# Squared relu attention: scores and value sums in turns of four, finished sums turned a unit later

### What is the reference?

```python
def _L2_attn_ref(residual, w_fc, w_proj, ln_g, ln_b):
    x = _layernorm(residual, ln_g, ln_b)
    q = x.reshape(Bx, Tx, QH, D).transpose(0, 2, 1, 3)
    k = w_fc.reshape(-1, D)
    v = w_proj.T.reshape(-1, D)
    scores = jnp.einsum('bhtd,sd->bhts', q, k)
    p = jnp.square(jax.nn.relu(scores))
    out = jnp.einsum('bhts,sd->bhtd', p, v)
    out = out.transpose(0, 2, 1, 3).reshape(Bx, Tx, Cx)
    return residual + out

x = x + _L2_attn_ref(_layernorm(x, axis=-1), ...)
```

### Which lines change?

Scores and value sums of a unit are issued in two quads: four scores of unit v, four sums of unit v-1, four scores, four sums. The four banks of the scores are the same for every quad. The turn of a finished sum, which stood right behind its last product, now stands behind the first four scores of the unit that comes next; VectorE's addition to x, and the next norm's moments with it, move between the two fours of evictions. ScalarE scales the z of a group in the middle of the unit before the one that turns it, and the next norm's part on ScalarE comes a unit later. No operation is added or taken away.

```diff
--- before.py
+++ after.py
@@ -2452,12 +2452,15 @@
         self.units = [(g, pair, half) for g in range(GROUPS) for pair in range(self.QH // 2) for half in range(2)]
         self.score_use, self.sum_use, self.turn_use = [], [], []
         for v in range(len(self.units) + 1):
-            if v < len(self.units):
-                self.score_use.append([u.add("dve", at=(MT * v + m) % 4) for m in range(MT)])
+            self.score_use.append([])
+            for quad in range(2):
+                if v < len(self.units):
+                    self.score_use[v] += [u.add("dve", at=m) for m in range(4)]
+                if quad == 0 and v >= 3 and v % 2:
+                    self.turn_use.append(u.add("dve", at=6 + (v - 3) // 2 % 2))
             if v and v % 2 == 0:
-                n = v // 2 - 1
-                self.sum_use.append(u.add("act", at=4 + n % 2))
-                self.turn_use.append(u.add("dve", at=6 + n % 2))
+                self.sum_use.append(u.add("act", at=4 + (v // 2 - 1) % 2))
+        self.turn_use.append(u.add("dve", at=6 + (v // 2 - 1) % 2))
         u.close()
         self.squared = k.counter("squares_written", "act").reserve(MT * len(self.units))
         self.halved = k.counter("values_summed", "pe").reserve(len(self.units) // 2)
@@ -2466,13 +2469,10 @@
     def weights_read(self, v):
         return self.uses.filled(self.sum_use[v // 2]) if v % 2 else (self.halved, v // 2 + 1)
 
-    def pe_score(self, v):
+    def pe_score(self, v, quad):
         k, nc, pe, use = self.k, self.k.nc, self.k.pe, self.uses
         g, pair, half = self.units[v]
-        self.norm.pe_zT(min(GROUPS - 1, (v + 1) // 2))
-        for mark in self.norm.zT_in(g):
-            pe.wait_ge(*mark)
-        for j in range(self.MT // 2):
+        for j in (2 * quad, 2 * quad + 1):
             m, us = self.MT // 2 * half + j, self.score_use[v][2 * j:2 * j + 2]
             banks = [use.take(u) for u in us]
             for n, u in enumerate(us):
@@ -2480,75 +2480,97 @@
                 nc.tensor.matmul(banks[n], self.keys[rows, n, P * m:P * m + P], k.zT[rows, pair, 512 * g:512 * g + 512],
                                  start=True, stop=True).then_inc(use.fills(u), 1)
 
-    def pe_total(self, v):
-        k, nc, pe, use = self.k, self.k.nc, self.k.pe, self.uses
-        (g, pair, half), n = self.units[v], v // 2
-        u = self.sum_use[n]
-        bank = use.bank(u) if half else use.take(u)
-        for j in range(self.MT // 2):
+    def pe_total(self, v, quad):
+        nc, pe, use = self.k.nc, self.k.pe, self.uses
+        half, u = self.units[v][2], self.sum_use[v // 2]
+        bank = use.bank(u) if half or quad else use.take(u)
+        for j in (2 * quad, 2 * quad + 1):
             m = self.MT // 2 * half + j
             pe.wait_ge(self.squared, self.MT * v + 2 * j + 2)
             for head in range(2):
                 cols = slice(64 * head, 64 * head + 64)
                 mm = nc.tensor.matmul(bank[cols, :], self.values[:, head, m, cols], self.weights[v % 3][:, 2 * j + head, :],
                                       start=(m == 0), stop=(m == self.MT - 1))
-        mm.then_inc(use.fills(u) if half else self.halved.up(), 1)
-        if half:
-            pe.wait_ge(*use.emptied(u))
-            bank = use.take(self.turn_use[n])
-            for j in range(4):
-                tr = nc.tensor.transpose(bank[:, P * j:P * j + P], self.outT[n % 4][:, P * j:P * j + P], k.ident)
-            tr.then_inc(use.fills(self.turn_use[n]), 1)
-            if pair:
-                self.next.norm.pe_final(g)
+        if quad:
+            mm.then_inc(use.fills(u) if half else self.halved.up(), 1)
+
+    def pe_turn(self, n):
+        k, nc, use = self.k, self.k.nc, self.uses
+        k.pe.wait_ge(*use.emptied(self.sum_use[n]))
+        bank = use.take(self.turn_use[n])
+        for j in range(4):
+            tr = nc.tensor.transpose(bank[:, P * j:P * j + P], self.outT[n % 4][:, P * j:P * j + P], k.ident)
+        tr.then_inc(use.fills(self.turn_use[n]), 1)
+        if n % 2:
+            self.next.norm.pe_final(n // 2)
 
     def pe(self):
         self.k.pe.wait_ge(self.fetch.loaded)
-        for v in range(len(self.units) + 1):
-            if v < len(self.units):
-                self.pe_score(v)
-            if v:
-                self.pe_total(v - 1)
+        U = len(self.units)
+        for v in range(U + 1):
+            if v < U:
+                self.norm.pe_zT(min(GROUPS - 1, (v + 1) // 2))
+                for mark in self.norm.zT_in(self.units[v][0]):
+                    self.k.pe.wait_ge(*mark)
+            for quad in range(2):
+                if v < U:
+                    self.pe_score(v, quad)
+                if quad == 0 and v >= 3 and v % 2:
+                    self.pe_turn((v - 3) // 2)
+                if v:
+                    self.pe_total(v - 1, quad)
+        self.pe_turn(U // 2 - 1)
+
+    def act_copy_sums(self, n):
+        k, act, use, u = self.k, self.k.act, self.uses, self.sum_use[n]
+        act.wait_ge(*use.filled(u))
+        if n >= 4:
+            act.wait_ge(*use.filled(self.turn_use[n - 4]))
+        k.nc.scalar.copy(self.outT[n % 4], use.bank(u)).then_inc(use.empties(u), 1)
 
     def act(self):
         k, nc, act, use = self.k, self.k.nc, self.k.act, self.uses
-        for v in range(len(self.units) + 1):
-            if v < len(self.units):
+        U = len(self.units)
+        for v in range(U + 1):
+            if v < U:
                 self.norm.act_zT(min(GROUPS - 1, (v + 1) // 2))
                 for m, u in enumerate(self.score_use[v]):
+                    if m == 4:
+                        self.norm.act_twice(min(GROUPS - 1, (v + 2) // 2))
                     act.wait_ge(*use.emptied(u))
                     w = self.weights[v % 3][:, m, :]
                     nc.scalar.activation(w, w, ACT.Square).then_inc(self.squared.up(), 1)
             if v and v % 2 == 0:
-                n, u = v // 2 - 1, self.sum_use[v // 2 - 1]
-                act.wait_ge(*use.filled(u))
-                if n >= 4:
-                    act.wait_ge(*use.filled(self.turn_use[n - 4]))
-                nc.scalar.copy(self.outT[n % 4], use.bank(u)).then_inc(use.empties(u), 1)
-                if n % 2:
-                    self.next.norm.act_final(n // 2)
+                self.act_copy_sums(v // 2 - 1)
+            if v >= 5 and v % 4 == 1:
+                self.next.norm.act_final(v // 4 - 1)
+        self.next.norm.act_final(GROUPS - 1)
+
+    def dve_turned(self, n):
+        k, nc, dve, use = self.k, self.k.nc, self.k.dve, self.uses
+        g, u = n // 2, self.turn_use[n]
+        dve.wait_ge(*use.filled(u))
+        dve.wait_ge(self.z_added, g + 1)
+        xs = k.x[:, 4 * g:4 * g + 4, P * (n % 2):P * (n % 2) + P]
+        nc.vector.tensor_tensor(xs, xs, use.bank(u).rearrange("p (j n) -> p j n", j=4),
+                                ALU.add).then_inc(use.empties(u), 1)
+        if n % 2:
+            self.next.norm.dve_final(g, use.emptied(u))
 
     def dve(self):
         k, nc, dve, use = self.k, self.k.nc, self.k.dve, self.uses
-        for v in range(len(self.units) + 1):
-            if v < len(self.units):
-                self.norm.dve_zT(min(GROUPS - 1, (v + 1) // 2))
-                for m, u in enumerate(self.score_use[v]):
-                    dve.wait_ge(*use.filled(u))
-                    if v >= 3:
-                        dve.wait_ge(*self.weights_read(v - 3))
-                    nc.vector.tensor_scalar(self.weights[v % 3][:, m, :], use.bank(u), 0.0, None,
-                                            ALU.max).then_inc(use.empties(u), 1)
-            if v and v % 2 == 0:
-                n = v // 2 - 1
-                g, u = n // 2, self.turn_use[n]
+        U = len(self.units)
+        for v in range(U):
+            self.norm.dve_zT(min(GROUPS - 1, (v + 1) // 2))
+            for m, u in enumerate(self.score_use[v]):
+                if m == 4 and v >= 3 and v % 2:
+                    self.dve_turned((v - 3) // 2)
                 dve.wait_ge(*use.filled(u))
-                dve.wait_ge(self.z_added, g + 1)
-                xs = k.x[:, 4 * g:4 * g + 4, P * (n % 2):P * (n % 2) + P]
-                nc.vector.tensor_tensor(xs, xs, use.bank(u).rearrange("p (j n) -> p j n", j=4),
-                                        ALU.add).then_inc(use.empties(u), 1)
-                if n % 2:
-                    self.next.norm.dve_final(g, use.emptied(u))
+                if v >= 3:
+                    dve.wait_ge(*self.weights_read(v - 3))
+                nc.vector.tensor_scalar(self.weights[v % 3][:, m, :], use.bank(u), 0.0, None,
+                                        ALU.max).then_inc(use.empties(u), 1)
+        self.dve_turned(U // 2 - 1)
 
     def pool(self):
         k, nc, pool = self.k, self.k.nc, self.k.pool
```

### What does the profiler show before the change?

The page is one execution under the profiler, slowest core; times in us unless marked ns, Lnnn a source line. Parts: engine busy times, 40 slices in busy tenths (PEclk is TensorE's granted clock), DMA queues, the critical chain, the costliest instruction groups (busy, mean ns, idle before and its releaser), DMA issues. The chain is left out here.

```text
span 2614.4 us, 34521 instructions
## 1 busy us (share of the span) xinstructions
PE 2346.3 (90%) x13630; PEld 1593.0 (61%) x13630; DVE 1214.6 (46%) x2321; ACT 926.5 (35%) x2502; POOL 571.2 (22%) x587
## 2 busy tenths in 40 slices
PE   6886999998998999787899999699995899989999
PEld 5774777767675665223456656578872478744555
DVE  5763222265787563666334421400006466767442
ACT  2211222242773461554232232122223455434331
POOL 1541222232001011201344420133312100043110
PEclk9987999999999999898899999799997999989999
DMA  5015888740001000200000000322316833210000
GB/s 169 1 33 228 304 304 303 303 154 1 2 2 54 1 1 32 101 1 32 1 1 1 1 1 0 115 74 95 99 45 235 329 144 115 86 28 1 9 9 17
DMA packets 75383, 224.29 MB, mean 86 GB/s; under 512 B 9359, under 2 KB 52757, under 8 KB 65238
## 3 DMA queue, kind: packets, MB, share of 16 engines
q1 hardware_dynamic: 67894, 204.82, 21.5%
q0 software_dynamic: 7328, 17.26, 1.9%
HBM read 178.68 MB, written 45.17 MB: 86 GB/s over the span
## 5 line engine op out<-in xcount | busy, mean ns | idle before, releaser
L221 PE MATMUL psum<-arena 128*128 128x256 f32 (+4 forms) x3716 | 984.6, 422 | 15.9 <-ACT arena L231 3.9
L221 PEld LDWEIGHTS psum<-arena 128*128 128x128 f32 (+1 forms) x3716 | 679.9, 186 | 277.9 <-issue 128.1
L263 POOL TENSOR_SCALAR x_moments<-x_moments 128x4 f32<-128x4 f32 x48 | 12.8, 267 | 867.3 <-DVE x_moments L256 866.9
L1974 DVE TENSOR_REDUCE small<-psum 128x4 f32<-128x1024 f32 (+1 forms) x112 | 137.0, 1223 | 113.8 <-PE psum L1885 65.9
L1244 POOL DMA_INDIRECT l_out<-arena,slot_tables x79 | 78.6, 995 | 407.9 <-ACT arena L1422 234.0
L3610 PE MATMUL psum<-arena 128*128 128x512 bf16 x768 | 166.2, 379 | 0.0
L1947 ACT ACTIVATE arena<-psum,small 128x128 f32<-128x128 f32 (+1 forms) x384 | 148.8, 414 | 48.1 <-DVE small L1974 48.0
L1449 DVE TENSOR_TENSOR arena<-arena,psum 128x352 f32<-128x352 f32 x78 | 40.6, 521 | 253.8 <-ACT arena L1400 253.8
L1985 DVE COPY arena<-psum 128x512 f32<-128x512 f32 x224 | 143.3, 680 | 1.6 <-PE psum L1896 1.5
L1880 PE MATMUL psum<-arena 32*128 32x128 f32 (+1 forms) x1280 | 132.1, 337 | 0.0
L1947 ACT ACTIVATE z<-psum,small 128x128 f32<-128x128 f32 (+1 forms) x256 | 103.8, 426 | 75.1 <-DVE small L1974 75.1
(11 more groups left out here) (361 smaller groups left out, 3485.9 us busy)
## 6 DMA issues: line engine op xcount, KB each, us to landing
arena<-L_ffn_w_in SPq DMA_DIRECT2D x39, 2176.0 KB, 8.7
arena<-L_ffn_W_in SPq DMA_DIRECT2D x16, 1024.0 KB, 7.9
positions<-arena SPq DMA_DIRECT2D x16, 1024.0 KB, 5.2
arena<-positions SPq DMA_DIRECT2D x16, 1024.0 KB, 7.8
arena<-l_out SPq DMA_DIRECT2D x16, 512.0 KB, 8.0
positions<-arena SPq DMA_DIRECT2D x16, 512.0 KB, 4.8
arena<-positions SPq DMA_DIRECT2D x16, 512.0 KB, 8.4
arena<-ctx_in SPq DMA_DIRECT2D x2, 2048.0 KB, 10.5
```

Of the source, the lines that this page charges most:

```text
L221: last = nc.tensor.matmul(out, lhsT, rhs, start=(n == 0), stop=(n == len(pairs) - 1))
L1974: nc.vector.reduce_max(self.minus_top(h), use.bank(u).rearrange("p (h l) -> p h l", l=L), AX_X, negate=True).then_inc(self.topped.up(), 1)
```

### What were the times without the change?

| what | before |
|---|---|
| median of 3 runs | 2623.72 us (2616.61 to 2624.69) |
| the profiled execution | 2614.4 us span, mean granted TensorE clock 0.949 |
| TensorE matmul busy | 2346.3 us, 90% |
| VectorE, ScalarE, GpSimd busy | 1214.6, 926.5, 571.2 us |
| this stage, from its first score matmul to the first matmul of the next stage | 1047.41 to 1216.81 us |
| score matmuls (L2480), value sums (L2493) busy on TensorE | 72.8 us, 58.3 us |
| relu on VectorE (L2540), squares on ScalarE (L2521) busy | 79.7 us, 76.7 us |

### What was predicted before the run?

TensorE, waiting on VectorE's evictions and ScalarE's copies, was taken to set the stage's end. Seven pairs give 21 us, z about 2, new bank waits cost about 4: net 19 us, so 2604.5 us, range 2595 to 2613.

### Did it help?

Faster: a run takes 0.95% less time than it did.

The changed kernel takes 2594.07 us (median of 4 runs, 2592.72 to 2600.58) against 2624.2 us before (4 runs, 2616.61 to 2627.14). The ratio is 0.9905, with a 95% interval of 0.9882 to 0.9927: about 25 us faster, within 19 to 31 us; the two medians differ by 30.1 us. The profiled execution spans 2591.3 us, where the one before spanned 2614.4.

A forecast was written before the change was run, and what follows sets the result against it.

The forecast's parts named there:

- What binds: In this stage: TensorE sets its end by waiting; a pair of units takes 18.21 us, scores five to eight waiting for VectorE.
- Four sums between two fours of scores give VectorE time to empty the banks: At the score banks: evictions of 2.5 us get a period of about 3.5 us, ending waits of 0.6 to 0.7 us.
- The turn finds its copy finished: At the turn of a finished sum: TensorE no longer stands 0.69 us until ScalarE has copied the sum.
- A pair of units at 15.2 us: Two units at 7.0 to 7.3 us of matmuls each, plus 0.66 us for the turn: 3.0 us less per pair.
- The strongest way to the other side: Some 32 more changes between scores and sums each empty TensorE's pipeline for about 0.9 us; kernel ends at 2634 us.
- The wait ahead of the last z group shrinks by about 2 us: Ahead of the last z group's transposes: 4.99 us shrinks by about 2 only, VectorE still writing half of z next unit.
- New bank waits of about 4 us, where VectorE has a turned sum and the next norm's moments between two fours: Between two fours of evictions: VectorE's added work makes TensorE wait for banks, a loss of about 4 us in all.
- 21 us from seven pairs: Across the stage: seven pairs of units at 3.0 us less each; the first pair, tied to the stage's start, gives little.

### Why the kernel became faster, and where the prediction was right and wrong

The main cause: TensorE lost most of its waits in this stage, at unchanged work. The stage shrank from 169.40 to 144.00 us, and the kernel by 0.95%. Two parts of the change carry it, about equally, and share some of it: with the turn moved a unit later, and nothing else, the stage shrank by 15.5 us; with scores and sums in turns of four, and nothing else, by 13.45 us; with both, by 22.9 us. Scaling z ahead adds 2.5 us to both. The order in which they are added matters: with eight scores and eight sums in turn as before, the later turn and the z ahead together shrank the stage by 22.06 us, and the turns of four added 3.34 us to that.

**What binds: right.** The prediction said that TensorE sets the stage's end by standing still. Its idle time ahead of scores, turns and z transposes fell from 30.0 to 10.0 us (18.0, 5.5 and 6.5 to 5.4, 0.7 and 3.9), while VectorE and ScalarE were busy as long as before, within a microsecond over the whole kernel.

**Four sums between two fours of scores give VectorE time to empty the banks: right.** With this alone a unit without a turn fell from 8.43 to 7.57 us, and the recurring wait of 0.61 us was gone. The Trainium skill, on its page Perfetto Trace Analysis, section Optimization Strategy, says that one gap repeating on an engine that should be saturated can mean too little SBUF or PSUM for the next tile. The trace before agrees, with 0.61 us in 11 of the 16 units behind four full banks. The number of banks did not have to change: work that needs none of them was moved into the gap.

**The turn finds its copy finished: right.** The 0.69 us wait ahead of every turn but the last is gone from the trace, and with the later turn alone a pair of units took 16.87 us instead of 18.21. The gain of 1.34 us is twofold: the 0.69 us of waiting for the copy, and some 0.65 us of the four transposes themselves, which now stand in the gap ahead of the second four scores, so that a unit with a turn takes 8.43 us like one without.

**A pair of units at 15.2 us: too low.** It took 15.73 us, a gain of 2.48 and not 3.0 us. The term that was mis-sized is the change between scores and sums, for whose overlapping ends the prediction took off too much. With scores and sums in turns of two, and no wait for an engine anywhere, a unit rose from 7.57 to 8.28 us for four more changes: 0.20 us for a change to sums and 0.15 us back. By these prices a unit with one change each way would take 7.23 us (eight scores and eight sums at 0.43 us each, and 0.35), which lies within the prediction's 7.0 to 7.3 us; the two changes that the turns of four add, 0.35 us per unit, are what it left out. The strongest way to the other side put 0.9 us on each added change, a price that no run shows; the changes cost a fifth of that. The Trainium skill, on its page TensorEngine Tiling (Array Packing), section Tiling Modes, says that changing the tiling mode drains TensorE. The trace agrees as far as it goes: scores are 64*128 and sums 128*64 in its rows, and a change costs these 0.15 to 0.20 us. That draining is what costs them, no run here shows by itself.

**The wait ahead of the last z group shrinks by about 2 us: a little too small.** z is the normalised input that the scores need. The wait fell from 4.99 to 2.23 us, and half of that z is still written at the head of the next unit, as the prediction said: ScalarE's scaling waits 2.81 us for it. The two units there took 20.68 us instead of 26.32, 5.64 less, of which 2.48 is what a plain pair gained; 3.2 us are left for z. That includes the next norm's first moments, which stood ahead of VectorE's half of z before and now come behind it.

**New bank waits of about 4 us, where VectorE has a turned sum and the next norm's moments between two fours: wrong, and this is the step that failed.** None of that size came. Before, that work already stood ahead of a unit's first evictions, where it held up TensorE:

```profile
1141.58 1.99 PE L2480 MATMUL psum<-zT,arena 64*128 64x512 f32 x8
1141.68 0.69 DVE L2548 TENSOR_TENSOR x<-x,psum 128x512 f32<-128x512 f32 x1 [3.67 <-PE psum L2500]
1142.40 1.41 DVE L253 BATCH_NORM_STATS2 stats<-x 128x6 f32<-128x256 f32 x4
...
1144.76 3.85 DVE L2540 TENSOR_SCALAR arena<-psum 128x512 f32<-128x512 f32 x6
...
1146.19 2.33 PE L2480 MATMUL psum<-zT,arena 64*128 64x512 f32 x8 [2.62 <-DVE arena L2540]
...
1185.34 3.62 PE L2480 MATMUL psum<-zT,arena 64*128 64x512 f32 x8 [1.91 <-DVE arena L2540]
```

The fence above is the timeline before, at the unit with the next norm's second moments: 2.62 us of wait instead of 0.61. (The row of six evictions is cut off where the view ends; the last line is the unit with the third moments.) After, in the place of the second moments:

```profile
1132.43 1.40 DVE L253 BATCH_NORM_STATS2 stats<-x 128x6 f32<-128x256 f32 x4
...
1134.78 2.48 DVE L2571 TENSOR_SCALAR arena<-psum 128x512 f32<-128x512 f32 x4
...
1136.31 2.23 PE L2480 MATMUL psum<-zT,arena 64*128 64x512 f32 x8
```

VectorE begins the second four evictions at 1134.78, behind the moments, and the next unit's scores start at 1136.31 without a wait; the scores lose 0.24 us within their row (2.23 instead of 1.99). VectorE had slack for it: between two plain fours of evictions it waits 1.30 us for scores. Only one new wait is to be seen, 1.28 us ahead of the next norm's first z transposes, where 0.34 us had been. So this term was not minus 4 us. The pair of units with the second moments took 15.73 us instead of 20.23, the one with the third 18.10 instead of 22.26. The gains are 2.0 and 1.7 us more than the 2.48 us of a plain pair: the term was plus 3.7 us. In the pair with the third moments part of it is TensorE's clock. Before, a wait of 1.91 us stood ahead of the second four scores, which then took 3.55 us at a granted clock of 0.53 (nearly all at 1.2 GHz), where they take 2.26 us elsewhere; after, the clock is 1.00 (2.4 GHz) throughout the pair.

**The sum.** The prediction had 21 us from seven pairs, 2 from z and minus 4 for new waits, 19 in all and 2604.5 us. The stage gave 25.4: seven pairs at 2.48 us are 17.4 us, the z wait adds 3.2, the pairs with moments add 3.7, a wait of 0.87 us for banks ahead of an earlier z group that went adds 0.9, and the rest, start of the stage included, 0.2. The median of 2594.07 us lies 0.9 us under the range of 2595 to 2613; the ratio times the time before that the prediction went by, 2623.72 us, is 2598.8 us. The direction was right, the size a quarter too small, and the sum came near only because the pairs were put 3.6 us too high where the moments were put 7.7 us too low; that part is luck.

The 6.1 us that the later turn and the turns of four share (15.52 and 13.45 against 22.90) can be placed by the same segments of the traces. The pair of units with the third moments holds 2.9 us of them: its wait of 1.91 us and the low clock behind it go with either part alone. The pair with the second moments holds 1.1 us, the first two units 0.8, four other pairs 1.4 together, and the pair with the last z group none.

What stays open: whether eight scores and eight sums in turn around the last z group and turns of four elsewhere would keep both gains; no run tried it. The 2.58 us that the turns of four lose there, with the z ahead in both kernels, speak for a trial.

### What carries over to other kernels?

When an engine waits for buffers to be emptied, look for work of its own that needs none of them and is already due, and put it into the gap; then price the finer turns by the start-to-start times at a change, since in this stage turns of four gained and turns of two lost 9.9 us of it again. A result that goes through two other engines and comes back (copy, turn, addition, moments) should not stand between two units of the engine that binds; a unit later only the last of the eight turns had a wait. Parts that remove the same wait do not add up: try each alone and both together before writing down what each is worth.

### What did the runs show of the hardware?

A wait of TensorE can cost more than itself. Granted clock in two stretches of the changed kernel, transposes and scores behind the 2.23 us wait ahead of the last z group (stretch, us, busy times, PEclk, DMA share, GB/s):

```profile
1094.04:1095.88 1.84, 1.84 (x9) 1.51 (x9) 0.75 (x1) 1.84 (x4) 0.00 (x0) 0.53 0.00 0
1095.88:1099.20 3.32, 3.32 (x13) 1.46 (x12) 1.40 (x4) 1.95 (x5) 0.00 (x0) 0.75 0.01 2
```

And with eight scores and eight sums in turn, the turn a unit later and the z scaled ahead, where the same instructions follow eight sums without a wait:

```profile
1100.31:1101.33 1.02, 1.02 (x9) 0.85 (x9) 0.33 (x1) 1.02 (x3) 0.00 (x0) 1.00 0.00 0
1101.33:1106.18 4.85, 4.54 (x22) 1.74 (x21) 4.14 (x8) 4.30 (x8) 0.00 (x0) 1.00 0.00 2
```

A granted clock of 0.53 is nearly all at the lower level, 1.2 GHz, and 1.00 is 2.4 GHz. After a wait of 2.23 us the transposes and the four scores took 4.58 us together, without it 2.94 (the scores counted at the 1.92 us of an undisturbed row): 1.64 us on top of the wait. With the later turn alone, after 3.47 us, they took 5.62 us at 0.50, 2.68 us on top. So these two waits cost about 1.75 times their length. The addition does not grow with the wait: with turns of four alone, after 4.99 us, the same instructions took 5.62 us again.

Nor does the length alone decide. In the kernel before, the stretch behind the 2.62 us wait at the second moments kept the full clock, and the one behind the 1.91 us wait at the third moments did not:

```profile
1146.19:1152.03 5.84, 5.77 (x25) 1.69 (x25) 3.53 (x6) 4.55 (x9) 4.07 (x6) 1.00 0.00 0
1185.34:1188.89 3.55, 3.55 (x9) 1.06 (x9) 2.33 (x4) 3.36 (x7) 1.16 (x2) 0.53 0.00 0
```

Ahead of both waits TensorE had made four scores in 1.99 us. What tells the two apart, the rows do not show.
